# A factorisation-and-tower kernel: four tiles of 512 rows cut into five of 256, 512, 512, 512 and 256, with second buffers and other places for the tower's parts

### What is the reference?

```python
e = jnp.stack([tbl_0[ids[:, 0]], ..., tbl_31[ids[:, 31]]], axis=1)      # 2048 x 32 x 64
p = e[:, ids_x, :]; q = e[:, ids_y, :]                                  # the 496 pairs
pw = jnp.einsum('bpi,pij->bpj', p, w)
z = jnp.einsum('bpj,bpj->bp', pw, q)
h = jnp.concatenate([z, dense_ctx], axis=1)
h = jnp.maximum(h @ W_top1 + b_top1, 0.0)
h = jnp.maximum(h @ W_top2 + b_top2, 0.0)
y = h @ W_top3
```

### What does the change do?

The five tiles have 2, 4, 4, 4 and 2 blocks. In a narrow tile (256 rows) two column units share one PSUM slot and one prod slot (a "pack"), and one VectorE instruction multiplies both where their targets allow; turns there take four twins instead of two. z_x and the first half of z get a second buffer, which the second layer's results share; the ring of prod_x goes from 4 to 3. A tower part comes after the projections of half a visit, in visits without a turn, from the third of these on, spread evenly. In the last tile the crosses end earlier, the cross sums are turned ahead of the last visit, the first layer starts with the banks that are complete, and VectorE takes half of the last tower's activations and half of the last copy of z.

```diff
-TILE_BLOCKS = [4, 4, 4, 4]
+TILE_BLOCKS = [2, 4, 4, 4, 2]
...
+PACK = [BLOCKS // b for b in TILE_BLOCKS]
+PACKS = [COLUMNS // p for p in PACK]
+PACK0 = [sum(PACKS[:t]) for t in range(TILES + 1)]
...
-    start = {g: min(n for n, u in enumerate(COLUMN_UNITS) if u[:2] == ("twin", GROUP * g)) if t == 0 else 1
-             for g in CROSS}
+    def first(g):
+        return min(n for n, x in enumerate(COLUMN_UNITS) if x[:2] == ("twin", GROUP * g)) // PACK[t]
+    start = {g: first(g) if t == 0 else 1 for g in CROSS}
     queue = [("cross", s, g, blk) for s, g in CROSSES for blk in range(TILE_BLOCKS[t])]
-    out, credit, stop = [], 0.0, COLUMNS - (VISIT if t == 0 else 2)
-    for n, u in enumerate(COLUMN_UNITS):
-        out.append(u + (None,))
+    out, credit, stop = [], 0.0, PACKS[t] - {0: VISIT, TILES - 1: 2 * VISIT}.get(t, 2)
+    for n in range(PACKS[t]):
+        out.append(("pack", n))
         if queue and n >= start[queue[0][2]]:
             credit += len(queue) / max(stop - n, 1)
...
-TOWER_VISITS = [1, 2, 3, 4, 5, 7, 9, 11]
+TOWER_FROM = 2
...
+    visits = [(t, n) for t in range(TILES) for n in range(PACKS[t]) if n % VISIT == VISIT - 1 or n == PACKS[t] - 1]
+    ends = [(t, unit_of_pack(t, n)) for t, n in visits]
     turns = {}
     for t in range(1, TILES):
         limit = ends[-1]
-        for k in range(TWINS - 2, -1, -2):
-            first = min(u for u, x in enumerate(UNITS[t]) if turned_for(x) > k)
+        by = 2 * PACK[t]
+        for k in range(TWINS - by, -1, -by):
+            ks = tuple(range(k, k + by))
...
     towers = {}
     for t in range(1, TILES):
-        spots = [s for s in mids if s[0] == t and s[1] > 1]
-        for n, v in enumerate(TOWER_VISITS):
-            towers[spots[v]] = ("M", t - 1, n - 1) if n else ("F", t - 1, 0)
+        middles = [(t, unit_of_pack(t, n + VISIT // 2 - 1)) for n in range(0, PACKS[t] - VISIT // 2, VISIT)]
+        spots = [m for m in middles if not any(s in turns for s in ends if m <= s < (t, m[1] + VISIT))][TOWER_FROM:]
+        for n in range(MLP + 1):
+            spot = spots[n * (len(spots) - 1) // MLP]
+            towers.setdefault(spot, []).append(("M", t - 1, n - 1) if n else ("F", t - 1, 0))
+    towers.setdefault(ends[-2], []).append(("F", TILES - 1, 0))
...
+            if (t, u) not in ends:
+                out += towers.get((t, u), [])
                 continue
...
+            for q in quads:
+                add_quad(out, *q)
+            last = visits[ends.index((t, u))][1]
+            lo, hi = last // VISIT * VISIT * PACK[t] // 2, (last + 1) * PACK[t] // 2
+            quads = [(t, q) for q in range(lo, hi)]
             if (t, u) in turns:
                 out.append(turns[t, u])
+            out += towers.get((t, u), [])
...
-        z_x = sb("z_x", [P, BLOCKS, P])
+        z_x = sb("z_x", [P, 2, BLOCKS, P])
         sel = sb("sel", [P, 2 * 32])
         ident = sb("ident", [P, P])
-        z_sb = sb("z_sb", [P, ZBANKS, TB])
+        z_head = sb("z_head", [P, 2, 2, TB])
+        z_tail = sb("z_tail", [P, ZBANKS - 2, TB])
...
+        def activated(t, n):
+            if t < TILES - 1:
+                return s_act, t * MLP + n + 1
+            return (s_act_v, n // 2 + 1) if n % 2 else (s_act, t * MLP + n // 2 + 1)
+        def z(t, G):
...
+        def z_free(t, G):
+            return (t - 1) * MLP if G < 2 else (t - 1) * MLP + H1 // P
...
-                wait(act, s_flip, t)
+                wait(act, s_flip, t - 1)
...
+                targets = sorted(m for kind, _, m in units if kind == "twin")
+                if len(targets) == 2 and targets[0] < targets[1]:
+                    lo, hi = targets
+                    last = dve.tensor_tensor(into.rearrange("p n (j c) -> p n j c", j=2),
+                                             slot[:, :, :].rearrange("p n (j c) -> p n j c", j=2),
+                                             vT[:, lo:hi + 1:hi - lo, 0:width(t)].unsqueeze(1).to_broadcast(
+                                                 [P, 2, 2, width(t)]), ALU.mult)
+                elif len(targets) == 2:
+                    lo = targets[0]
+                    last = dve.tensor_tensor(into.rearrange("p n (j c) -> p (n j) c", j=2),
+                                             slot[:, :, :].rearrange("p n (j c) -> p (n j) c", j=2),
+                                             vT[:, lo:lo + 1, 0:width(t)].to_broadcast([P, 4, width(t)]), ALU.mult)
                 else:
-                    dve.wait_ge(s_vlone, t * GROUPS + GROUPS - a)
-                    target = v_lone[:, :, 0:width(t)]
-                dve.tensor_tensor(prod[:, n % PROD_RING, :, 0:width(t)], proj[RING.index(("U", t, u)) % PROJ_RING][:, :, 0:width(t)],
-                                  target, ALU.mult).then_inc(s_prod, 1)
+                    for i, (kind, a, m) in enumerate(units):
+                        at = columns(t, n * PACK[t] + i)
+                        if kind == "twin":
+                            target = vT[:, m:m + 1, 0:width(t)].to_broadcast([P, 2, width(t)])
+                        else:
+                            target = v_lone[:, :, 0:width(t)]
+                        last = dve.tensor_tensor(into[:, :, at], slot[:, :, at], target, ALU.mult)
+                last.then_inc(s_prod, 1)
...
+            def z_copy(t, G):
+                dve.wait_ge(s_red, (t + 1) * QUADS)
+                dve.wait_ge(s_tower, z_free(t, G))
+                for q in range(2, 4):
+                    part = slice(32 * q, 32 * q + 28)
+                    last = dve.tensor_copy(z(t, G)[part, :], z_ps[part, 0:width(t)])
+                last.then_inc(s_z_v, 1)
+            def tower(t, n):
+                dve.wait_ge(s_tower, t * MLP + n + 1)
+                c = n - H1 // P
+                into, bias = (h1_sb[:, n, 0:width(t)], b1_sb[:, n:n + 1]) if c < 0 else (
+                    h2(t, c), b2_sb[:, c:c + 1])
+                dve.tensor_scalar(into, desk(t, n), bias, 0.0, op0=ALU.add, op1=ALU.max).then_inc(s_act_v, 1)
...
+                    last = project_cross(into, t, x)
+                else:
+                    for n in range(x[1] * PACK[t], (x[1] + 1) * PACK[t]):
+                        last = project_column(into[:, :, columns(t, n)], t, *COLUMN_UNITS[n])
+                last.then_inc(s_proj, 1)
...
-                    N = t * COLUMNS + 2 * n + q // 2
+                    i = 2 * n + q // 2
+                    N = PACK0[t] + i // PACK[t]
                     last = pe.matmul(z_ps[32 * q:32 * q + 32, 0:width(t)], lhsT=sel[:, 30 - 2 * slot:62 - 2 * slot],
-                                     rhs=prod[:, N % PROD_RING, q % 2, 0:width(t)],
+                                     rhs=prod[:, N % PROD_RING, q % 2, columns(t, i)],
                                      start=(slot == 0), stop=(slot == SLOTS - 1 or n == QUADS - 1))
...
+            def first_layer(t, n, G):
+                last_G = CROSS_BANK - 1 if t == TILES - 1 else ZBANKS - 1
+                return pe.matmul(desk(t, n), lhsT=w1_sb[:, G, n * P:(n + 1) * P], rhs=z(t, G),
+                                 start=(G == 0), stop=(G == last_G))
...
+            def first_layer_of_last(t):
+                pe.wait_ge(s_prod, UNIT0[TILES])
+                pe.wait_ge(s_z, t * CROSS_BANK + CROSS_BANK - 1)
+                pe.wait_ge(s_flat, t + 1)
+                for n in range(H1 // P):
+                    for G in (0, 1, CROSS_BANK):
+                        first_layer(t, n, G)
+                z_whole(t)
+                pe.wait_ge(s_z_v, 1)
+                for n in range(H1 // P):
+                    first_layer(t, n, CROSS_BANK - 1).then_inc(s_tower, 1)
...
-                    wait(pe, s_act, items - 1 if (kind, t) == ("M", TILES - 1) and n else items)
+                    wait(pe, s_act, items)
```

More of the change, by code:

```diff
@@ L53, with members, needs @@
 MLP = H1 // P + H2 // P + 1
[L56 to L63, removed]
+def members(t, x):
+    return COLUMN_UNITS[x[1] * PACK[t]:(x[1] + 1) * PACK[t]]
+def needs(t, x):
+    if x[0] == "cross":
+        return {x[1]}
+    out = set()
+    for kind, a, m in members(t, x):
+        out |= {a, m} if kind == "twin" else set(range(GROUP * a, GROUP * a + GROUP))
+    return out
 def tile_units(t):
-    start = {g: min(n for n, u in enumerate(COLUMN_UNITS) if u[:2] == ("twin", GROUP * g)) if t == 0 else 1
-             for g in CROSS}
+    def first(g):
+        return min(n for n, x in enumerate(COLUMN_UNITS) if x[:2] == ("twin", GROUP * g)) // PACK[t]
+    start = {g: first(g) if t == 0 else 1 for g in CROSS}
     queue = [("cross", s, g, blk) for s, g in CROSSES for blk in range(TILE_BLOCKS[t])]
-    out, credit, stop = [], 0.0, COLUMNS - (VISIT if t == 0 else 2)
-    for n, u in enumerate(COLUMN_UNITS):
-        out.append(u + (None,))
+    out, credit, stop = [], 0.0, PACKS[t] - {0: VISIT, TILES - 1: 2 * VISIT}.get(t, 2)
+    for n in range(PACKS[t]):
+        out.append(("pack", n))
         if queue and n >= start[queue[0][2]]:
```

(138 more changed lines are left out.)

55 lines of the change are left out of this document (23 added, 32 removed).

### What does the profiler show before the change?

How to read it: one execution, slowest core, us unless ns; L and a number is a source line. 1 busy time by engine, 2 the same in 40 slices (tenths; PEclk the granted TensorE clock), 3 DMA queues, 4 the chain that set the end, 5 groups by cost and what they waited for, 6 DMA issues and landing times.

```text
span 868.3 us, 14659 instructions
## 1 busy us (share of the span) xinstructions
PE 787.6 (91%) x4048; PEld 284.2 (33%) x4048; DVE 611.5 (70%) x539; ACT 570.0 (66%) x4217; POOL 484.1 (56%) x518
## 2 busy tenths in 40 slices
PE   0356989799998999999998999999998999999988
PEld 0122323233333333333333333333332333333333
DVE  0234678689885667788886567788887457788850
ACT  0010676699966559597766649688775648788862
POOL 6777777777777777527347777617437771000000
PEclk9988899999999999999999999999999899999999
DMA  8311311111111111001001111101001110000000
GB/s 314 121 27 26 101 27 27 28 27 29 28 26 28 27 29 27 21 10 28 15 15 28 26 30 27 27 6 29 18 13 27 27 29 7 1 2 1 1 1 0
DMA packets 18495, 27.83 MB, mean 32 GB/s; under 512 B 8864, under 2 KB 9136, under 8 KB 17776
## 3 DMA queue, kind: packets, MB, share of 16 engines
q0 software_dynamic: 16384, 16.81, 8.6%
q1 hardware_dynamic: 1312, 8.53, 2.6%
q10 hardware_dynamic: 720, 1.58, 0.5%
HBM read 26.87 MB, written 0.01 MB: 31 GB/s over the span
## 4 chain that ended last, share of the span: by engine, by line
PE 83%; POOL 7%; ACT 4%; issue 4%; DVE 2%; DMA 0%; ACTq 0%
PE proj L579 36%; PE z_ps L593 18%; PE proj L582 13%; POOL rows L362 7%; PE desk_ps L613 7%; PE proj L554 3%; PE desk_ps L620 3%; ACT prod_x L434 3%; PE proj L569 2%; DVE prod L509 1%; ACT v_lone L421 1%; PE proj L613 1%; DVE prod_x L522 1%; PE proj L620 0%; ACT z_sb L440 0%
## 5 line engine op out<-in xcount | busy, mean ns | idle before, releaser
L362 POOL DMA_INDIRECT rows<-tbl,ids_sb x512 | 483.4, 944 | 235.3 <-issue 154.2
L434 ACT ACTIVATE prod_x<-prod_x 128x64 f32<-128x64 f32 x2048 | 489.8, 241 | 84.1 <-DVE prod_x L522 53.7
L509 DVE TENSOR_TENSOR prod<-proj,vT 128x1024 f32<-128x1024 f32 x352 | 416.2, 1216 | 107.5 <-PE proj L579 107.1
L434 ACT ACTIVATION_READ_ACCUMULATOR prod_x<-prod_x 128x1 f32 x2048 | 384.5, 188 | 0.0
L579 PE MATMUL proj<-vT,w_sb 64*128 64x512 f32 x1408 | 364.9, 626 | 18.2 <-DVE prod L509 7.1
L579 PEld LDWEIGHTS proj<-vT,w_sb 64*128 64x128 f32 x1408 | 127.8, 191 | 215.4 <-issue 92.8
L522 DVE TENSOR_TENSOR prod_x<-proj,rows 128x1024 f32<-128x1024 f32 x128 | 155.8, 1218 | 52.6 <-PE proj L582 52.2
L593 PE MATMUL z_ps<-prod,sel 128*32 128x512 f32 x1472 | 176.8, 598 | 0.0
L582 PE MATMUL proj<-w_sb,vT 64*128 64x512 f32 x512 | 138.5, 617 | 0.0
L421 ACT ACTIVATE v_lone<-vT 64x512 f32<-64x512 f32 x64 | 40.2, 628 | 109.5 <-DVE vT L496 108.7
L496 DVE COPY vT<-proj 128x1024 f32<-128x1024 f32 (+1 forms) x40 | 40.4, 1009 | 66.4 <-PE proj L554 66.4
(11 more groups left out here) (25 smaller groups left out, 59.0 us busy)
## 6 DMA issues: line engine op xcount, KB each, us to landing
rows<-tbl,ids_sb POOLq DMA_INDIRECT x512, 2.4
w_sb<-w_cols SPq DMA_DIRECT2D x1, 2944.0 KB, 23.2
w_sb<-w_cols SPq DMA_DIRECT2D x1, 1920.0 KB, 15.7
w_sb<-w_cols SPq DMA_DIRECT2D x1, 1408.0 KB, 10.9
w_sb<-w_cols SPq DMA_DIRECT2D x1, 1024.0 KB, 7.4
w_sb<-w ACTq DMA_DIRECT2D x1, 1024.0 KB, 4.8
w_sb<-w ACTq DMA_DIRECT2D x1, 512.0 KB, 6.0
w_sb<-w_cols SPq DMA_DIRECT2D x1, 384.0 KB, 3.1
```

The source lines that it names most:

```text
L362: pool.indirect_dma_start(rows[:, turn % GROUP_RING, blk, at:at + EMBED], None, tables[field], bass.IndirectOffsetOnAxis(ap=ids_sb[:, FIRS ...
L434: last = act.activation(x, x, ACT.Copy, accum_out=z_x[:, blk, at + p:at + p + 1])
L509: dve.tensor_tensor(prod[:, n % PROD_RING, :, 0:width(t)], proj[RING.index(("U", t, u)) % PROJ_RING][:, :, 0:width(t)], target, ALU.mult). ...
```

### How fast was the old version?

| what | value |
|---|---|
| median of 3 runs | 868.92 us (865.91 to 869.03) |
| the profiled execution's own time | 870.07 us |
| its span | 868.3 us |
| TensorE busy | 787.6 us, 91% of the span |
| TensorE weight loads busy | 284.2 us, 33% |
| VectorE busy | 611.5 us, 70% |
| ScalarE busy | 570.0 us, 66% |
| GpSimd busy | 484.1 us, 56% |
| mean granted clock of TensorE | 0.976 |

### Did it help?

The kernel now needs 1.7% less time.

The changed kernel takes 853.37 us (median of 4 runs, 853.07 to 853.44) against 868.88 us in the same comparison: a ratio of 0.9829 with a 95% interval of 0.9808 to 0.985, so 1.7% faster.

What follows compares the result with a forecast made beforehand. The prediction took TensorE to bound the kernel: 868.9 us, less 20 for tower pauses and 3 for the tail, plus 4 for a slower clock and 8 for narrow matmuls, gave 858 us, range 842 to 876.

Steps and rivals of the forecast that it cites:

- the pause at each tower: A tower's first layer on TensorE waits for ScalarE's copy of turned cross sums: 14.8 us in four waits, three mid-kernel.
- "faster": For the whole kernel, the outcome given a chance of 0.70, against 0.15 for same and 0.15 for slower.
- The price of the pause: At the three mid-kernel towers, 20 us to be regained: 12 us of waiting and about 8 us of slower clock.
- 8 us of slow clock after them: After three mid-kernel waits, the first eight passes take 6.57 us instead of 3.63, about 8 us more over three.
- The means: At the towers, turning the cross sums a visit earlier, with second buffers, should give back 20 us.
- The head: Up to about 160 us, idle time moves but does not shrink; 4 us charged for a slower clock after it.
- the cross behind the fourth unit: In the second tile, this cross needs the first eight field pairs, gather 128 in all, hence about 160 us as before.
- Narrow matmuls: 256-column matmuls keep their number of weight loads, which stay hidden; 8 us charged for the last tile.
- The rival of 30 us for unhidden loads: In the last tile, weight loads add some 30 us to narrow matmuls, for 882 us; slower had 0.15.
- The tail: The kernel's last 28.3 us, 22.3 busy: half the rows should save 3 us of the 6 idle.

### Why was the prediction right, and where its steps missed?

The forecast was 858 us (842 to 876); the time is 853.4 us, 15.5 us less than before. The main cause is the one it put first, the pause at each tower, but not in the way that it described. The chances fitted less well: with 2% as the line between faster and same, the measured 1.7% is the same, and so was the forecast's own 858 (1.3%), yet "faster" got 0.70.

**The main cause: ScalarE's order at the towers.** In the kernel before, two sums of the new tile stand in ScalarE's order ahead of the copy of the old tile's turned sums, and with a single z_x (the buffer of the cross sums) they cannot start until TensorE has turned it. ScalarE idles 10.0 us, then works off the sums while the copy waits behind them, and TensorE waits 4 us for the copy, in each of three tiles. Two runs show it, each with four tiles and one small edit to the kernel before: a second z_x (with one slot fewer in the ring of prod_x) gave 851.5 us from 870.0, and moving only the turn ahead of the first new sum gave 850.75. Each does at least as much as the whole change: ratios of 0.9791 and 0.9773 against 0.9829. Five tiles with the old buffer rule and the old place of the turn took 872.0 us, no faster than the kernel before; with the turn and the five tower parts behind it one visit earlier they took 850.3. The Trainium skill, "Perfetto Trace Analysis", section "Tensor Engine Instruction (MATMUL, LD_WEIGHTS)", says that ScalarE keeps strictly to first in, first out; the trace agrees, as the copy started at 276.8 us though its input was ready from about 266 us.

**The price of the pause: 20 us forecast, 18.5 us measured** (870.0 - 851.5, the second z_x alone; 19.2 between the two profiled executions). The forecast added 12 us of waits and 8 us of slow clock after them, read off a first-layer part of 6.57 us beside one of 3.63 at a granted clock of 0.87 in that stretch. With the second z_x alone, idle time behind 174 us fell by 12.1 us and busy time by 7.1, so both terms are real and about as large as forecast. The three parts behind the waits took 5.37, 6.57 and 6.63 us, 7.7 us more than three of 3.63. A wait of 4 us thus costs about 6.

**The means were misread.** The prediction said that the change turns the sums a visit earlier. At the towers in mid-kernel it does not: by the schedule the sums are turned later, after six of the next tile's sums in the order instead of two (after four where the next tile is the narrow last one). Only the last tile's own sums are turned sooner, ahead of its last visit. The change is safe only by the second z_x, which frees those sums from the turn.

**The head: forecast as unchanged in idle time, plus 4 us for the clock.** Idle time up to 174 us fell from 62.7 to 56.5 us, at a clock of 0.91 instead of 0.93; no run shows what that clock costs by itself. The narrow first tile fills the early wait for gathers (14.8 us busy by 44 us, against 9.1), then TensorE stalls for 16.4 us in the second tile, as forecast: its rows come at the gathers' pace, 143 by 174 us before and after. The stated reason, the cross behind the fourth unit, is only where the stall shows. With the second tile's crosses started late the kernel took 855.7 us, and waits for gathered rows took the place of that stall (46.9 us in all against 31.1 + 16.4).

**A wait that was not foreseen: the last tile.** TensorE idles 5.7 us between 700 and 760 us, 4.6 of them for gathered rows at a turn of four twins. GpSimd had stood idle for 50.6 us before it could gather them, waiting by the profile for VectorE's product of a cross, that is for a slot of the ring of rows. This takes back most of the 6.2 us of the head. What a different place of the last crosses of that tile would do was not tried.

**Narrow matmuls: 8 us forecast in the last tile, about 2 measured.** At a granted clock of 1.00 a 256-column projection took 129 ns of busy time against 254 for 512 columns, the half. The last tile's 352 took 46.5 us, 1.8 us more than 352 times 127 ns. The mean over the kernel is 139 ns, since the first tile's took 147 each, in a head with idle time and a clock of 0.96. The rival of 30 us for unhidden loads did not come about. The Trainium skill, "TensorE: Matmul & The Clock Gate", section "Step-by-step: what each phase is for", says that the next weights load while the present matmul runs. The trace agrees: 32 passes of the last first layer took 7.10 us, 222 ns each and half of the 454 ns of a 512-column pass (3.63 us for eight), with a load of about 190 ns before every one.

**The tail: 3 us forecast for the halved rows**, and its idle time fell from 6.0 to 2.9 us. The size is right, the reason is not: with four tiles of 512 rows and the rest of the change it fell to 3.2 us all the same. So the rearranged last tower brings it, and not the narrow last tile; which part of the rearrangement does was not separated.

**The five tiles gain nothing here.** The same change with four tiles of 512 rows took 849.7 us, ratio 0.9767 (0.974 to 0.9794), against 0.9829 (0.9808 to 0.985) with five: 3.7 us less by the medians, 5.4 by the ratios. In the profiles idle time is equal (65.2 and 65.1 us) and busy time 3.6 us longer with five. The narrow matmuls do not make it: projections and quads, the two largest groups that they belong to, take 545.5 us with five tiles and 546.1 with four. What differs is the granted clock: 0.91 over the first 174 us and 0.94 from 700 to 760, where the two stalls lie that only the five tiles have, against 0.95 and 1.00 with four. That this clock is the cost was not shown.

**How the sum came near.** The forecast put pauses and tail at 23 us and charged the five tiles 12 us for clock and narrow matmuls. With four tiles the gain was 20.3 us (870.0 - 849.7), so the first was put 2.7 us too high; the five tiles cost 3.7 to 5.4 us, so the second was put 6.6 to 8.3 us too high. That the two errors work against each other is luck; together they leave 3.9 to 5.6 us, where 858 was 4.6 too high.

**What stays open:** five tiles with the turn early and the tower's parts close behind it took 850.3 us (0.9755 to 0.9804), level with four tiles, and the changed kernel 853.4 (0.9808 to 0.985). In the profiles the former has 2.4 us less busy and 1.2 us less idle time. So the cost of the five tiles may hang on the late places of the tower's parts; no run isolates that, nor which narrow tile, first or last, costs the busy time.

### What carries over to other kernels?

When an engine that is not the bottleneck delays the one that is, look at what stands ahead of the late instruction in its order, and what that in turn waits for: here work that could not start yet stood in front of work that the bottleneck needed. Either reorder it or remove its dependence by a second buffer; each gave about 2%. Cutting the ends of a pipeline finer moves idle time around when the feed (here 143 gathers in 174 us) keeps its pace, so count the feed first.

### What was not expected of the hardware?

The 4 us waits cost more than their length. In the kernel before, the first-layer parts after the three waits took 5.37, 6.57 and 6.63 us instead of 3.63. By its mean clock of 0.56, the second ran for the most part at the lower of the clock's two levels, 1.2 GHz (a granted clock of 0.50), and a later part of the same tower at the upper one, 2.4 GHz (1.00). Two windows of the kernel before, around these two parts:

```profile
474.20:480.90 6.70, 6.62 (x10) 2.65 (x12) 0.00 (x0) 3.66 (x32) 5.18 (x6) 0.56 0.13 32
...
488.40:492.10 3.70, 3.70 (x12) 1.51 (x12) 1.62 (x2) 0.81 (x8) 2.79 (x4) 1.00 0.12 27
```

In all, 7.1 us of TensorE's busy time vanished with three waits. But not every wait is followed by the lower clock. At the last tower TensorE waits 2.7 us for the same copy in the kernel before, with a second z_x alone, and with only the turn one visit earlier. The part behind that wait, in this order:

```profile
843.62 3.67 PE L613 MATMUL desk_ps<-z_sb,w_sb 128*128 128x512 f32 x8 [2.74 <-ACT z_sb L440]
...
824.44 3.67 PE L613 MATMUL desk_ps<-z_sb,w_sb 128*128 128x512 f32 x8 [2.74 <-ACT z_sb L440]
...
823.78 6.72 PE L613 MATMUL desk_ps<-z_sb,w_sb 128*128 128x512 f32 x8 [2.73 <-ACT z_sb L440]
```

In the third the granted clock from 823 to 830 us was 0.51, at the lower level. That part took 3 us longer, and this execution was the slowest of its four (853.3 us, with a median of 850.75).

A busy time that is equal before and after (787.6 and 786.5 us) can hide such a gain behind another loss, here the 3.6 us that the five tiles add.
